# The first head's mask on ScalarE, Wout loads at other tiles, logit halves in one piece, and the first scores amid the value projections

## The chip, the cores and the metric

One core of a Trainium2 chip. The time is that of one execution on the device, in microseconds; lower is better. The core has TensorE (PE in the profile), VectorE (DVE), ScalarE (ACT), GpSimd (POOL) and SyncE (SP), each with a queue of its own that it works off in order. Semaphores tie them together. SP issues all DMAs of this kernel.

## What is computed

Graph attention over 2048 nodes of 256 features with eight heads, and a mixture of experts with two of eight chosen. What matters here is the attention:

```python
q = (x @ Wq).reshape(h, n, d)                 # k and v likewise; h = 8, n = 2048, d = 256
a = jnp.einsum('hnd,hmd->hnm', q, k) * scale
a = a + adj + adj
mask = adj == 0.0
a = jnp.where(mask, -1000000.0, a)
a = jnp.where(mask, 0.0, softmax(a))
out = jnp.einsum('hnm,hmd->hnd', a, v).transpose(1, 0, 2).reshape(n, h * d) @ Wout
x = x + out                                   # x was layer-normed ahead of the projections
x = x + experts(layernorm(x))
```

The bias of a logit is thus 2 adj, and a masked place must come out far below all others. Since the reshape to heads is a plain one, a head's 2048 rows come from 256 rows of x; the kernel works with a "position" order of keys (p, c, r) in which adj has to be read as (p, r, c).

## The kernel before, in words

Matmuls run in f16 pairs: each f32 operand is split into a hi part, which ScalarE copies, and a lo part, which VectorE makes by subtraction, and three matmuls give one product (helper `three`, lines 463 to 465). Weights are loaded in 13 pieces (`piece`, 8 of Wk and Wq, then Wv piece 0, the first Wout piece, Wv pieces 1 to 3) and four late pieces of Wout; `split_hi` (L709) and `split_lo` (L802) split them.

A head has these stages. `keys_queries`: 16 chunks (`KQ_BANKS`, four to six PSUM banks in turn). `values_out`: 16 chunks in the order `VO_ORDER` (v0 v1 v2 o0 v3 o1 v4 o2 v5 o3 v6 o4 v7 o5 o6 o7; an o chunk multiplies a v chunk by this head's Wout). Each chunk is 12 matmuls of 256 columns, then `copy_proj` (ScalarE, L677) and `split_proj` (VectorE, L860). Then 16 query tiles t: `scores` (24 matmuls of 512 columns into banks 0 to 3, in two halves), `bias_half` (VectorE, L874: logits = scores + 2 bias, with the running maximum; the second half is followed by negmax, L880), `exp_row` (ScalarE, L682, with the row sum), `probs_hi` (ScalarE, two halves, L697), `probs_lo` (VectorE, two halves, L893), `move_probs` (SP: four transposing DMAs into pT), `weigh` (32 matmuls, L560 and L562, two tiles behind the scores), `copy_out` (ScalarE, L704), `add_rows` (VectorE, L907 and L911, three tiles behind).

Head 0 and the last head are written out; heads 1 to 6 are one loop body. The next head's keys and queries are put between the last two weighings of a head. The last head also takes statistics of each finished row (in `add_rows`) and norms it (`second_norm`) for the experts.

The bias is made in head 0 only: `load_adj` brings a raw tile of adj (1 MB, two slots), `mask` (VectorE, L927) writes MASKED where adj is 0, `add_adj` (GpSimd, L437) adds the raw tile, `store_bias` writes the tile to DRAM, and later heads read it back (`load_bias`).

The order on every engine is that of the code. In head 0 before: scores(0) come first and wait for all splits of the keys and queries, among which stand mask(0) and mask(1); then the values. VectorE's step t is probs_lo(t-1), row_scale(t-1), first half of t, (in the last head second_norm(t-4)), add_rows(t-3), second half of t, mask(t+2), a Wout split for t = 4 to 7, the next head's row statistics at t = 4, their norm at t = 6, the xT split at t = 9. ScalarE's step t is a Wout split_hi, Exp(t), probs_hi(t) twice, copy_out(t-2). SP's step t is move_probs(t), store_bias(t+2), load_adj(t+4), and for t = 1 to 4 a load into the one Wout staging tile, which for t > 1 waits for the split of the piece before it.

## Time and profile before

| | |
|---|---|
| median of 3 runs | 1981.36 us (1981.05 to 1981.86) |
| the profiled execution | 1981.59 us, span of its instructions 1979.8 us |
| PE busy | 1873.4 us (95%) |
| DVE busy | 1208.0 us (61%) |
| ACT busy | 788.8 us (40%) |
| POOL busy | 135.9 us (7%) |
| mean granted clock of TensorE | 0.983 |

The profile is one execution. Shares of busy time are averages over stages: a head's tiles, its projections and the experts have limits of their own, so the timeline of one tile says more than the table. In the lists, "a <- b" means that a waited for b, and what b names is what ended the wait last. A busy time that is longer than an instruction's usual one is time in which it was held up.

### The profile page before, as it was taken

What the parts mean: (1) busy time and instruction counts of PE and PEld (TensorE: products, weight loads), DVE (VectorE), ACT (ScalarE), POOL (GpSimd) and SP (SyncE); (2) the same over time, 40 slices, a digit from 0 to 9 for tenths busy, and PEclk for the clock granted to TensorE, in tenths of its full rate; (3) what the DMA queues carried; (4) which work ended last, traced back from release to release, by engine and by line L of the source; (5) the groups of instructions that cost most, each with busy time, mean ns of one, the idle gap of its engine ahead of it and who ended that gap; (6) DMA issues with size and microseconds to landing.
All of it is one profiled execution on the core that took longest, in us unless ns stands there. A gap on an engine that the chain in (4) does not pass through costs nothing.

```text
span 1979.8 us, 32205 instructions
## 1 busy us (share of the span) xinstructions
PE 1873.4 (95%) x11473; PEld 1130.1 (57%) x11473; DVE 1208.0 (61%) x2102; ACT 788.8 (40%) x1014; POOL 135.9 (7%) x80
## 2 busy tenths in 40 slices
PE   6877799999999999999999999999999999887999
PEld 4533357555755566556655675557555764444666
DVE  6777974665466546665566546654665466667544
ACT  4423244444344435444444434443344343343322
POOL 2243320000000000000000000000000001113000
PEclk9988999999999999999999999999999999998999
DMA  8469881898279836985399719982798367752000
GB/s 284 129 187 244 236 211 44 204 209 205 55 170 212 200 81 148 214 197 128 86 222 205 176 45 214 211 202 57 172 211 204 78 144 171 171 131 88 12 11 22
DMA packets 578084, 306.33 MB, mean 155 GB/s; under 512 B 544116, under 2 KB 556422, under 8 KB 559494
## 3 DMA queue, kind: packets, MB, share of 16 engines
q1 hardware_dynamic: 577926, 304.18, 63.8%
q8 instruction: 104, 1.70, 0.3%
q14 instruction: 54, 0.44, 0.1%
HBM read 151.01 MB, written 18.87 MB: 86 GB/s over the span
## 4 chain that ended last, share of the span: by engine, by line
PE 78%; DVE 10%; issue 8%; ACT 2%; DMA 1%; SPq 1%; DVEq 0%; POOL 0%; ACTq 0%
PE psum L560 17%; PE psum L463 17%; PE psum L464 17%; PE psum L465 17%; PE psum L562 9%; DVE p_lo L893 3%; DVE logits L874 3%; ACT p_hi L697 1%; DMA adj_raw<-in_adj 1%; DVE bias L927 1%; DVE rows L911 1%; DVE out_sum L907 0%; SPq L341 0%; DVE stats L811 0%; ACT logits L682 0%
## 5 line engine op out<-in xcount | busy, mean ns | idle before, releaser
L560 PE MATMUL psum<-vo,pT 128*128 128x512 f16 x2048 | 678.6, 382 | 22.2 <-DMA pT<-p_lo 22.2
L893 DVE TENSOR_TENSOR p_lo<-logits,p_hi 128x1024 f16<-128x1024 f32 x256 | 344.2, 1380 | 369.2 <-ACT p_hi L697 344.5
L562 PE MATMUL psum<-vo,pT 128*128 128x256 f16 x2048 | 561.3, 274 | 0.0
L682 ACT ACTIVATE logits<-logits,negmax 128x2048 f32<-128x2048 f32 x128 | 256.2, 2002 | 721.1 <-DVE negmax L880 721.1
L463 PE MATMUL psum<-k_mem,q_mem 128*128 128x512 f16 x1024 | 392.0, 383 | 49.4 <-DVE max_a L874 19.2
L464 PE MATMUL psum<-k_mem,q_mem 128*128 128x512 f16 x1024 | 391.9, 383 | 0.0
L465 PE MATMUL psum<-k_mem,q_mem 128*128 128x512 f16 x1024 | 391.5, 382 | 0.0
L560 PEld LDWEIGHTS psum<-vo,pT 128*128 128x128 f16 x2048 | 201.5, 98 | 267.8 <-issue 30.0
L697 ACT ACTIVATE p_hi<-logits 128x1024 f16<-128x1024 f32 x256 | 257.3, 1049 | 47.3 <-ACT logits L682 22.1
L562 PEld LDWEIGHTS psum<-vo,pT 128*128 128x128 f16 x2048 | 201.4, 98 | 35.7
L463 PE MATMUL psum<-xT_hi,w_parts 128*128 128x256 f16 x768 | 211.1, 275 | 6.3 <-issue 4.9
L464 PE MATMUL psum<-xT_lo,w_parts 128*128 128x256 f16 x768 | 211.1, 275 | 0.0
L465 PE MATMUL psum<-xT_hi,w_parts 128*128 128x256 f16 x768 | 210.9, 275 | 0.0
L463 PEld LDWEIGHTS psum<-k_mem,q_mem 128*128 128x128 f16 x1024 | 100.8, 98 | 178.1 <-issue 63.8
L874 DVE CUSTOM_DVE_ANT_0 logits<-psum,bias 128x1024 f32<-128x1024 f32 x128 | 156.7, 1224 | 53.1 <-PE psum L465 25.4
L874 DVE CUSTOM_DVE_ANT_0 logits<-psum,bias,max_a 128x1024 f32<-128x1024 f32 x128 | 164.0, 1281 | 29.9 <-PE psum L465 27.3
L465 PEld LDWEIGHTS psum<-k_mem,q_mem 128*128 128x128 f16 x1024 | 101.0, 99 | 123.5 <-issue 4.6
L464 PEld LDWEIGHTS psum<-k_mem,q_mem 128*128 128x128 f16 x1024 | 100.9, 98 | 108.6 <-issue 3.8
L433 POOL TENSOR_TENSOR ln_r<-ln_v,minus_half 128x1 f32<-128x1 f32 (+1 forms) x24 | 14.4, 599 | 1376.6 <-DVE ln_v L819 1376.5
L437 POOL TENSOR_TENSOR bias<-bias,adj_raw 128x2048 f32<-128x2048 f32 x16 | 92.9, 5803 | 169.6 <-DVE bias L927 169.6
L907 DVE TENSOR_TENSOR out_sum<-psum,out_lo 128x256 f32<-128x256 f32 x128 | 53.8, 420 | 60.5 <-ACT out_lo L704 60.5
L778 ACT ACTIVATE adj_raw<-psum,b1T 128x512 f32<-128x512 f32 x64 | 44.0, 687 | 117.1 <-PE psum L465 116.1
(120 smaller groups left out, 1847.5 us busy)
## 6 DMA issues: line engine op xcount, KB each, us to landing
bias<-bias_tiles SPq DMA_DIRECT2D x112, 1024.0 KB, 4.8
adj_raw<-in_adj SPq DMA_DIRECT2D x16, 1024.0 KB, 7.6
bias_tiles<-bias SPq DMA_DIRECT2D x16, 1024.0 KB, 5.2
pT<-p_hi SPq DMA_TRANSPOSE x256, 3.4
pT<-p_lo SPq DMA_TRANSPOSE x256, 3.2
x_raw<-in_x SPq DMA_DIRECT2D x8, 256.0 KB, 2.7
rows<-in_x SPq DMA_DIRECT2D x2, 1024.0 KB, 15.2
logits<-in_L_ffn_w SPq DMA_DIRECT2D x8, 256.0 KB, 3.5
```

The lines of the kernel that those rows point to most:

```text
L437: nc.gpsimd.tensor_tensor(by_position(bias[:, t % 2]), by_position(bias[:, t % 2]), by_column(adj_raw[:, t % 2]), ALU.add).then_inc(bias_m ...
L463: nc.tensor.matmul(o, a_hi, b_hi, start=first, stop=False)
L464: nc.tensor.matmul(o, a_hi, b_lo, start=False, stop=False)
L465: return nc.tensor.matmul(o, a_lo, b_hi, start=False, stop=last)
L560: nc.tensor.matmul(o, pT[:, slot, 0, b], vo[:, b].rearrange("p a d -> p (a d)"), start=(b == 0), stop=False)
L562: mm = nc.tensor.matmul(o[:, D:2 * D], pT[:, slot, 1, b], vo[:, b, 0], start=False, stop=(b == NT - 1))
L682: nc.scalar.activation(logits[:, par], logits[:, par], ACT.Exp, bias=negmax[:, par:par + 1], scale=1.0, accum_out=rowsum[:, par:par + 1]). ...
L697: nc.scalar.activation(p_hi[:, cols], logits[:, t % 2, cols], ACT.Copy).then_inc(p_hi_ready, 1)
L778: nc.scalar.activation(hid[:, n % 2], bank(n % 2), ACT.Gelu, bias=b1T[:, n:n + 1], scale=1.0 / W_SCALE).then_inc(gelu_ready, 1)
L874: nc.vector.tensor_tensor_reduce(logits[:, par, cols], psum[:, 2 * half:2 * half + 2].rearrange("p b n -> p (b n)"), bias[:, par, cols], 2 ...
L893: nc.vector.tensor_tensor(p_lo[:, cols], logits[:, t % 2, cols], p_hi[:, cols], ALU.subtract).then_inc(p_lo_ready, 1)
L907: nc.vector.tensor_tensor(out_sum[:], bank(OUT0 + par)[:, 0:D], out_lo[:, par], ALU.add).then_inc(sums_made, 1)
```

## The change

- MASKED becomes -2^100. On ScalarE, `sign_adj` writes the sign of the raw tile into bias, `square_sign` squares it with a scale of 2^50 (2^100 where adj is not 0, else 0); on VectorE, `make_bias` adds MASKED and the raw tile in one pass. VectorE's mask and GpSimd's add go.
- These steps have other places: Sign(t+1) and Square(t+1) behind copy_out(t-2) in ScalarE's step t, make_bias(t+1) behind add_rows(t-3) in VectorE's. Tiles 0 and 1 are made amid the values.
- In all heads VectorE's two bias halves stand together, ahead of second_norm and add_rows, and probs_lo(t-1) stands ahead of both at every t.
- In all heads scores(0) and what hangs on it stand ahead of the seventh value chunk (`FIRST_AT = 6`) instead of ahead of the first. `VO_BANKS` and the waits are changed to fit.
- The three remaining Wv pieces are split at chunks 1, 3 and 5 instead of 2, 3 and 4. The late Wout pieces are loaded behind tiles 2, 5, 8 and 11 (before: 1 to 4) and split at tiles 4, 7, 10 and 13 (before: 4 to 7).
- SP stores tile t+1 and loads adj tile t+3 at its step t, and waits for the stores of one slot instead of both before it reads bias back.

```diff
--- before.py
+++ after.py
@@ -16,7 +16,7 @@
 W_SCALE = 64.0
 K_SCALE = 0.25
 Q_SCALE = 0.125
-MASKED = -1.0e30
+MASKED = -2.0 ** 100
 MAX_FLOOR = -1.0e6
 TINY = 1.0e-30
 EPS = 1e-5
@@ -127,7 +127,9 @@
         XT_BANK = 4
         X2_BANKS = (4, 5, 0, 1, 2, 3, 4, 5)
         KQ_BANKS = tuple((4, 5, 0, 1, 2, 3)[j % 6] for j in range(16))
-        VO_BANKS = (4, 5, 0, 1, 2, 3, 4, 5, 0, 1, 2, 3, 4, 5, 2, 3)
+        VO_BANKS = (2, 3, 0, 1, 4, 5, 4, 5, 0, 1, 2, 3, 4, 5, 2, 3)
+
+        FIRST_AT = 6
 
         VO_ORDER = [("v", 0), ("v", 1), ("v", 2), ("o", 0)]
         for later in range(3, C):
@@ -173,7 +175,8 @@
         sums_made = sem("sums_made")
         rows_added = sem("rows_added")
         adj_loaded = [sem(f"adj_loaded{i}") for i in range(2)]
-        mask_made = sem("mask_made")
+        adj_signed = sem("adj_signed")
+        adj_squared = sem("adj_squared")
         bias_made = sem("bias_made")
         bias_stored = [sem(f"bias_stored{i}") for i in range(2)]
         bias_loaded = [sem(f"bias_loaded{i}") for i in range(2)]
@@ -364,20 +367,18 @@
             sp.wait_ge(w_split, NW - 1)
             for t in range(NT):
                 if t >= NT - 2:
-                    if t == NT - 2:
-                        for k in range(2):
-                            sp.wait_ge(bias_stored[k], 8 * NT)
+                    sp.wait_ge(bias_stored[t % 2], 8 * NT)
+                    own_wait(sp)
                     load_bias(t, t + 2 - NT)
                 move_probs(t, t)
-                if t + 2 < NT:
-                    store_bias(t + 2)
-                if t + 4 < NT:
-                    load_adj(t + 4)
-                if 1 <= t <= NL:
-                    i = NW + t - 1
-                    if t > 1:
-                        sp.wait_ge(wo_split, t)
-                    src, st, _, _ = piece(i)
+                if 1 <= t < NT - 1:
+                    store_bias(t + 1)
+                if 1 <= t < NT - 3:
+                    load_adj(t + 3)
+                if t % 3 == 2 and t // 3 < NL:
+                    if t > 2:
+                        sp.wait_ge(wo_split, t // 3 + 1)
+                    src, st, _, _ = piece(NW + t // 3)
                     sp.dma_start(st, src).then_inc(wo_loaded, 16)
 
             with sp.Fori(1, H - 1) as h:
@@ -432,18 +433,8 @@
                 pool.wait_ge(ln_steps, base + 1)
                 nc.gpsimd.tensor_tensor(ln_r[:, cols], ln_v[:, cols], minus_half[:, cols], ALU.pow).then_inc(ln_steps, 1)
 
-            def add_adj(t):
-                pool.wait_ge(mask_made, t + 1)
-                nc.gpsimd.tensor_tensor(by_position(bias[:, t % 2]), by_position(bias[:, t % 2]),
-                                        by_column(adj_raw[:, t % 2]), ALU.add).then_inc(bias_made, 1)
-
             power(slice(0, 2), 0)
-            for t in range(7):
-                add_adj(t)
-            power(slice(0, 2), 6)
-            for t in range(7, NT):
-                add_adj(t)
-            with pool.Fori(2, H) as h:
+            with pool.Fori(1, H) as h:
                 power(slice(0, 2), 6 * h)
 
             for t in range(NT):
@@ -500,14 +491,16 @@
             def values_out(h, first):
                 pj = h * PJ + KQ
                 for j, (kind, c) in enumerate(VO_ORDER):
+                    if j == FIRST_AT:
+                        scores(h, 0)
                     b = VO_BANKS[j]
                     before = [i for i in range(j) if VO_BANKS[i] == b]
-                    if before:
+                    if b < 4 and j >= FIRST_AT and before[-1] < FIRST_AT:
+                        pe.wait_ge(logits_ready, h * (2 * NT) + b // 2 + 1)
+                    elif before:
                         pe.wait_ge(proj_split, pj + before[-1] + 1)
-                    elif b < 4:
-                        pe.wait_ge(logits_ready, h * (2 * NT) + b // 2 + 1)
                     else:
-                        pe.wait_ge(proj_split, pj)
+                        pe.wait_ge(proj_split, h * PJ + max(i for i in range(KQ) if KQ_BANKS[i] == b) + 1)
                     if kind == "v":
                         if first:
                             pe.wait_ge(w_split, WV_AT + c // 2 + 1)
@@ -533,7 +526,7 @@
                 rows_of = slice(t * P, (t + 1) * P)
                 for half in range(2):
                     if t == 0:
-                        pe.wait_ge(proj_split, h * PJ + KQ)
+                        pe.wait_ge(proj_split, h * PJ + KQ + 2 * (2 - half))
                     else:
                         pe.wait_ge(logits_ready, s2 - 1 + half)
                         if t == 1:
@@ -568,7 +561,6 @@
                 transpose_rows(X2_BANKS[g], x2_norm[:, 2 * g:2 * g + 2], 2 * H + 2 * g + 2)
 
             def head(h, first, last):
-                scores(h, 0)
                 values_out(h, first)
                 scores(h, 1)
                 for t in range(2, NT):
@@ -714,30 +706,57 @@
                 scale = wts_all[:, i // (2 * EQ):i // (2 * EQ) + 1] if i % 2 else W_SCALE
                 nc.scalar.activation(hi, st, ACT.Copy, scale=scale).then_inc(e_hi_ready, 1)
 
+            def sign_adj(t):
+
+                par = t % 2
+                act.wait_ge(adj_loaded[par], 16 * (t // 2 + 1))
+                if t >= 2:
+                    act.wait_ge(bias_stored[par], 16 * (t // 2))
+                    act.wait_ge(logits_ready, 2 * (t - 2) + 2)
+                else:
+                    act.wait_ge(w_split, 2 * t + 6)
+                own_wait(act)
+                nc.scalar.activation(by_position(bias[:, par]), by_column(adj_raw[:, par]), ACT.Sign).then_inc(adj_signed, 1)
+
+            def square_sign(t):
+
+                act.wait_ge(adj_signed, t + 1)
+                nc.scalar.activation(bias[:, t % 2], bias[:, t % 2], ACT.Square, scale=2.0 ** 50).then_inc(adj_squared, 1)
+
             def head(h, first, last):
-                for j in range(2):
+                for j in range(len(VO_ORDER)):
+                    if first and j in (1, 3, 5):
+                        split_hi(WV_AT + 2 + j // 2)
                     copy_proj(h, KQ + j)
-                exp_row(h, 0)
-                for j in range(2, len(VO_ORDER)):
-                    if first and j in (2, 3, 4):
-                        split_hi(WV_AT + j)
-                    copy_proj(h, KQ + j)
-                    if j == 5:
+                    if first and j == 1:
+                        sign_adj(0)
+                    if first and j == 2:
+                        square_sign(0)
+                    if j == FIRST_AT:
+                        exp_row(h, 0)
+                    if j == FIRST_AT + 2:
                         if first:
                             act.wait_ge(w_split, NW - 1)
                         probs_hi(h, 0, 0)
-                    if j == 7:
+                    if j == FIRST_AT + 4:
                         probs_hi(h, 0, 1)
+                    if first and j == FIRST_AT + 6:
+                        sign_adj(1)
+                    if first and j == FIRST_AT + 8:
+                        square_sign(1)
                 for t in range(1, NT):
                     if t == 9 and not last:
                         copy_xT(XT_BANK, xT_hi[:], h + 2)
-                    if first and 4 <= t < 4 + NL:
-                        split_hi(NW + t - 4)
+                    if first and t % 3 == 1 and 0 < t // 3 <= NL:
+                        split_hi(NW + t // 3 - 1)
                     exp_row(h, t)
                     for half in range(2):
                         probs_hi(h, t, half)
                     if t >= 2:
                         copy_out(h, t - 2)
+                    if first and t + 1 < NT:
+                        sign_adj(t + 1)
+                        square_sign(t + 1)
                 if last:
                     for g in range(6):
                         copy_x2T(g)
@@ -916,16 +935,12 @@
                     row_stats(rows[:, t], par, 2 * H + t + 1)
                     add_eps(slice(par, par + 1), 2 * H + t + 1)
 
-            def mask(t):
+            def make_bias(t):
+
                 par = t % 2
-                dve.wait_ge(adj_loaded[par], 16 * (t // 2 + 1))
-                if t >= 2:
-                    dve.wait_ge(bias_stored[par], 16 * (t // 2))
-                else:
-                    dve.wait_ge(w_split, 2 * t + 6)
-                own_wait(dve)
-                nc.vector.tensor_scalar(by_position(bias[:, par]), by_column(adj_raw[:, par]), 0.0, MASKED,
-                                        ALU.is_equal, ALU.mult).then_inc(mask_made, 1)
+                dve.wait_ge(adj_squared, t + 1)
+                nc.vector.scalar_tensor_tensor(by_position(bias[:, par]), by_position(bias[:, par]), MASKED,
+                                               by_column(adj_raw[:, par]), ALU.add, ALU.add).then_inc(bias_made, 1)
 
             def second_norm(t):
                 par = t % 2
@@ -933,40 +948,37 @@
                 normalise(x2_norm[:, t], rows[:, t], par, 6 * H + 6 * t + 6)
 
             def head(h, first, last):
-                for half in range(2):
-                    bias_half(h, 0, half, first)
                 for j in range(len(VO_ORDER)):
-                    if first and j in (2, 3, 4):
-                        split_lo(WV_AT + j)
-                    if first and j == 9:
-                        mask(2)
+                    if first and j in (1, 3, 5):
+                        split_lo(WV_AT + 2 + j // 2)
+                    if first and j == 4:
+                        make_bias(0)
+                    if j == FIRST_AT:
+                        for half in range(2):
+                            bias_half(h, 0, half, first)
                     split_proj(h, KQ + j)
-                    if j in (6, 8):
-                        probs_lo(h, 0, (j - 6) // 2)
+                    if j in (FIRST_AT + 4, FIRST_AT + 5):
+                        probs_lo(h, 0, j - FIRST_AT - 4)
+                if first:
+                    make_bias(1)
                 row_scale(h, 0)
-                for half in range(2):
-                    bias_half(h, 1, half, first)
-                if first:
-                    mask(3)
-                for t in range(2, NT):
-                    if t == 2:
-                        bias_half(h, 2, 0, first)
+                for t in range(1, NT):
+                    if t > 1:
+                        for half in range(2):
+                            probs_lo(h, t - 1, half)
+                        row_scale(h, t - 1)
                     for half in range(2):
-                        probs_lo(h, t - 1, half)
-                    row_scale(h, t - 1)
-                    if t > 2:
-                        bias_half(h, t, 0, first)
+                        bias_half(h, t, half, first)
                     if last and t >= 4:
                         second_norm(t - 4)
                     if t >= 3:
                         if first and t == 3:
                             dve.wait_ge(rows_loaded, 32)
                         add_rows(h, t - 3, last)
-                    bias_half(h, t, 1, first)
-                    if first and t + 2 < NT:
-                        mask(t + 2)
-                    if first and 4 <= t < 4 + NL:
-                        split_lo(NW + t - 4)
+                    if first and t + 1 < NT:
+                        make_bias(t + 1)
+                    if first and t % 3 == 1 and 0 < t // 3 <= NL:
+                        split_lo(NW + t // 3 - 1)
                     if not last:
                         if t == 4:
                             head_stats(h + 1)
@@ -995,8 +1007,6 @@
                 if j % 2 == 0:
                     split_lo(2 + j // 2)
                 split_proj(0, j)
-                if j in (11, 13):
-                    mask((j - 11) // 2)
             head(0, True, False)
             with dve.Fori(1, H - 1) as h:
                 head(h, False, False)
```

## Rows read from the trace of the kernel before

**Rows 1.** Windows: length, then busy us (instructions) per engine, clock, DMA; one middle stretch.

```profile
350.00:600.00 250.00, 248.87 (x1504) 146.97 (x1503) 146.42 (x267) 108.33 (x135) 1.39 (x2) 1.00 0.74 172
```

**Rows 2.** Waits of TensorE over the whole run: us in total, times, longest.

```profile
PE psum L560 <- DMA pT<-p_lo: 22.2, 4, 9.4
PE psum L463 <- DVE max_a L874: 19.2, 8, 3.6
PE psum L463 <- DVE q_mem L860: 8.4, 1, 8.4
```

**Rows 3.** Timeline of VectorE, first head: start us, duration us, instruction, idle before it.

```profile
108.67 1.28 DVE L874 CUSTOM_DVE_ANT_0 logits<-psum,bias,max_a 128x1024 f32<-128x1024 f32 x1
...
113.64 6.37 DVE L893 TENSOR_TENSOR p_lo<-logits,p_hi 128x1024 f16<-128x1024 f32 x2 [1.47 <-ACT p_hi L697]
...
122.46 1.28 DVE L874 CUSTOM_DVE_ANT_0 logits<-psum,bias,max_a 128x1024 f32<-128x1024 f32 x1
```

**Rows 4.** Timeline of VectorE: second half of tile 1; then the first head's last tile.

```profile
83.21 1.28 DVE L874 CUSTOM_DVE_ANT_0 logits<-psum,bias,max_a 128x1024 f32<-128x1024 f32 x1 [1.36 <-PE psum L465]
...
278.98 2.36 DVE L893 TENSOR_TENSOR p_lo<-logits,p_hi 128x1024 f16<-128x1024 f32 x2 [3.50 <-ACT p_hi L697]
...
281.63 1.22 DVE L874 CUSTOM_DVE_ANT_0 logits<-psum,bias 128x1024 f32<-128x1024 f32 x1
...
283.77 1.28 DVE L874 CUSTOM_DVE_ANT_0 logits<-psum,bias,max_a 128x1024 f32<-128x1024 f32 x1
```

**Rows 5.** Timeline of SP's DMA issues, first head.

```profile
109.09 0.43 SPq L320 DMA_DIRECT2D adj_raw<-in_adj  x1
127.13 0.38 SPq L381 DMA_DIRECT2D wo_stage<-in_L_gnn_Wout  x1
```

**Rows 6.** Timeline of VectorE: second halves, tiles 1, 14, 15 (head 1); 1, 15 (last).

```profile
348.39 1.28 DVE L874 CUSTOM_DVE_ANT_0 logits<-psum,bias,max_a 128x1024 f32<-128x1024 f32 x1 [1.36 <-PE psum L465]
...
478.57 1.28 DVE L874 CUSTOM_DVE_ANT_0 logits<-psum,bias,max_a 128x1024 f32<-128x1024 f32 x1 [0.27 <-PE psum L465]
...
488.95 1.28 DVE L874 CUSTOM_DVE_ANT_0 logits<-psum,bias,max_a 128x1024 f32<-128x1024 f32 x1 [0.36 <-PE psum L465]
...
1604.28 1.28 DVE L874 CUSTOM_DVE_ANT_0 logits<-psum,bias,max_a 128x1024 f32<-128x1024 f32 x1 [1.36 <-PE psum L465]
...
1770.78 1.28 DVE L874 CUSTOM_DVE_ANT_0 logits<-psum,bias,max_a 128x1024 f32<-128x1024 f32 x1
```

**Rows 7.** Timeline of VectorE and ScalarE, last head: norm to half; last copy, last sum.

```profile
1631.83 0.15 DVE L823 TENSOR_TENSOR ln_t<-ln_r 128x1 f32<-128x1 f32 x1
...
1635.36 1.28 DVE L874 CUSTOM_DVE_ANT_0 logits<-psum,bias,max_a 128x1024 f32<-128x1024 f32 x1
...
1788.86 0.39 ACT L704 ACTIVATE out_lo<-psum 128x256 f32<-128x256 f32 x1 [6.49 <-PE psum L562]
...
1790.48 0.42 DVE L907 TENSOR_TENSOR out_sum<-psum,out_lo 128x256 f32<-128x256 f32 x1
```

**Rows 8.** Timeline of ScalarE, first head, tile 3.

```profile
110.18 2.00 ACT L682 ACTIVATE logits<-logits,negmax 128x2048 f32<-128x2048 f32 x1 [9.29 <-DVE negmax L880]
...
112.41 2.00 ACT L697 ACTIVATE p_hi<-logits 128x1024 f16<-128x1024 f32 x2
114.32 0.36 ACT L704 ACTIVATE out_lo<-psum 128x256 f32<-128x256 f32 x1
114.59 1.05 ACT L709 ACTIVATE wo_hi<-wo_stage 128x1024 f16<-128x1024 f32 x1
```

**Rows 9.** Timeline of ScalarE: copy of the last chunk of keys and queries.

```profile
33.54 0.60 ACT L677 ACTIVATE q_mem<-psum 128x512 f16<-128x512 f32 x1 [0.71 <-PE psum L465]
```

**Rows 10.** Instructions by tile: ns min/median/max, first and last start, shapes.

```profile
L1042 DVE CAST pT<-adj_raw x64: 407/427/944, 1807.1 to 1973.8; 128x512 f16<-128x512 f32 x64
L927 DVE TENSOR_SCALAR bias<-adj_raw x16: 2027/2042/6130, 29.6 to 261.7; 128x2048 f32<-128x2048 f32 x16
...
L893 DVE TENSOR_TENSOR p_lo<-logits,p_hi x256: 1210/1224/5866, 67.4 to 1776.9; 128x1024 f16<-128x1024 f32 x128
```

## The prediction

> **What bounds the kernel now.** First its busy share in a middle stretch and the waits of TensorE, then the time lines of each engine. In the middle heads TensorE works 248.9 of 250 us [rows 1]: nothing that the change does there can be worth more than about a microsecond a head. TensorE's longest waits lie elsewhere: 22.2 us for the transposed probabilities, 19.2 us for the first logit half and 8.4 us before the very first scores [rows 2]. So the first and the last head are slow, and a query tile there costs what the ring VectorE, ScalarE, VectorE costs, not what TensorE costs.
>
> The first head: from second logit half to second logit half 13.79 us (108.67 to 122.46) [rows 3]. In that ring p_lo's two halves take 6.37 us, where a tile beside which GpSimd does nothing needs 2.36 [rows 3, 4]. GpSimd's add of the raw adjacency holds VectorE up for 4.0 us a tile. Four tiles are longer still, since SP stands from 109.09 to 127.13 before its second Wout load, waiting for a split that comes a tile later, and the transposes queue behind it [rows 5]. From tile 1 to tile 15 the stage takes 283.77 - 83.21 = 200.6 us [rows 4].
>
> The last head: 1770.78 - 1604.28 = 166.5 us for the same 14 steps, where head 1 takes 488.95 - 348.39 = 140.6 [rows 6]. Between the two logit halves stand the norm, the sums and the statistics: 1635.36 - 1631.83 = 3.5 us [rows 7]. They lie in the ring.
>
> **Part 1: bias halves ahead of sums and norms.** In the last head the 3.5 us move behind negmax. There VectorE waits for ScalarE: logit half to Exp 1.51 us, Exp to the first p_hi 2.23, p_hi to p_lo 1.23 [rows 3, 8], together 4.97, less 1.47 for the half and negmax themselves: 3.5 us of cover, just as much as moves into it. The ring is then 4.97 + 2.65 (p_lo to the first half, 278.98 to 281.63 [rows 4]) + 1.30 for one half behind another (my estimate from its 1.28 us) = 8.9 us, under TensorE's 10.4 (488.95 - 478.57 [rows 6]). TensorE becomes the bound. It would need 140.6 less the x transpose of the middle heads, about 1.1: 139.5, so 27.0 less up to the last logits. But today TensorE is ahead: from the last half (1770.78) to the copy behind the last weighing (1788.86 [rows 7]) it waits 1.3 us for that half and then has the x2 transposes and two weighings left. If it is the bound itself, a third weighing is left (5.2, half of 10.4) and the 1.3 are not waited: 3.9 back. And today the last row sum (1790.48) starts 1.2 us behind that copy's end, held up by a norm; that goes. Gain 27.0 - 3.9 + 1.2 = **24.3 us**. Bounds: 20 (the cover is exceeded, GpSimd's small adds fall on p_lo) to 26. In the middle heads the same reorder shortens a ring that is hidden under TensorE: nothing.
>
> **Part 2: the start.** The keys and queries end on TensorE at 33.5 us, and a chunk takes 1.31 us (0.60 of copy and 0.71 of waiting for TensorE [rows 9]), so 512 columns take 0.218 and a tile's 24 score matmuls 5.2. Sixteen value chunks (21.0) and two tiles' scores (10.4) would end at 64.9. New waits: v2 needs Wv piece 2, whose hi part ScalarE makes only behind the copy of v0, then VectorE its lo part at 1.22 (p_lo's form, [rows 10]): 37.8 instead of 36.1, 1.7 us. The first scores need the split of the fourth chunk, behind copy, Square(0), split_hi and split_lo of piece 3: 44.7 instead of 43.1, 1.6 us. The second half of scores(1) needs the last split: 0.3 us. VectorE then has make_bias(1) before tile 1: last split at 65.8, plus 2.2 and 0.35, then two halves: the second starts at 69.7. Today it starts at 83.2 [rows 4]. **-13.5 us**; with 2 us either way.
>
> **Part 3: the mask.** Removed per tile: VectorE's mask (2.04 us) [rows 10] and GpSimd's add with its 4.0 us of obstruction. Added: Sign and Square on ScalarE, one two-source pass on VectorE. What decides is the order. ScalarE runs Exp(t), both p_hi(t), copy_out, Sign(t+1), Square(t+1); VectorE runs half(t), sums, make_bias(t+1), p_lo(t), half(t+1). Behind make_bias's new wait are queued p_lo(t) and with it the transposes, and the logits of t+1, for which ScalarE's own next Exp waits. Everything stands in one ring. Its pieces: half to Exp 1.51; Exp to p_hi 2.23, p_hi to copy_out 1.91, copy_out to the next 0.27 [rows 3, 8]; Sign and Square at the 2.00 us of Exp, same 2048 elements, with 0.07 between, 4.07; hand-over 0.18; make_bias by the two-source row of 1024 elements (1.224, so 1.05 ns an element over 0.15 fixed) 2.30, in sequence 2.22; p_lo to the first half 2.65 [rows 4]; half behind half 1.30. Sum **16.3 us**, against 13.8. Fourteen steps: 228.2 against 200.6, **+27.6 us**, although the 200.6 hold the Wout stalls, which go (part 4).
>
> VectorE reads the raw tile with a step of eight elements in the new pass, ScalarE too. No row shows that in either. The mask reads it so today: 2.04 us, 0.92 ns an element, less than the 1.05 that a two-source pass has anyway [rows 10]; from that row I take no surcharge. Upper bound: the mask works at two elements a step (the unstrided cast does 512 in 0.427, so 0.54 ns each [rows 10]), and its step of two takes 1.85 ns where the cast's takes 1.08. If each strided step costs 1.85 ns in passes of one element a step too, make_bias takes 3.9 and Sign 3.9. ScalarE's lower bound is Copy's slope: 1.05 us for 1024 [rows 8], some 1.91 for 2048.
>
> The Trainium skill (SBUF — State Buffer, Door 1: The DMA port swizzle) says that a line of SBUF has 16 bytes, that full rate needs two hits in a line, and that each access to a new line pays. A step of eight f32 is 32 bytes, so by it every access pays; the slow mask agrees, and it leaves open how much one port alone pays. By that rule this change is slower; it is rival 1. The Trainium skill (ScalarE: Activation LUTs, What ACT_TABLE_LOAD costs) gives an ACTIVATE without pointer operands 186 ns + 0.833 ns an element, 1.89 us here; it bears on rival 2.
>
> **Part 4: Wout and what sits beside it.** Loads go out behind tiles 2, 5, 8 and 11 and the split that each waits for is a tile old: SP no longer stands. But four split_lo (1.14 in sequence, the last 0.6: 4.0 us) now lie between make_bias and p_lo, in the ring, and so do head 1's statistics, norm and xT split, some 3.8 us (the last head's like operations: 3.5 [rows 7]). Split_hi and the copies on ScalarE lie in its idle time before Exp. **+7.8 us.** SP also sends the first transposes only behind make_bias(1), store(1) and load(3), at about 69.6; behind 2 MB they land some 3 us late for p_hi(1): **+3** (0 to 5). Later loads are issued a ring and a half before their Sign. At tile 15 TensorE has idled about 8 us before the next keys, and starts at the lower of its clock levels: **+0.5**.
>
> **Part 5: scores amid the values in heads 1 to 7.** No new wait: eight chunks lie between the fourth chunk and its bank's next use, and TensorE is full there. 0.
>
> **Sum.** -13.5 + 27.6 + 7.8 + 3.0 + 0.5 - 24.3 = +1.1 us. The profiled execution took 1981.59 us (span 1979.8); the median of the runs is 1981.36. The sum against the first is 1982.7; less the 0.2 between the two it is **1982.5 us**. A large gain and a large loss that happen to be equal.
>
> **Rivals.** (1) *Strided passes pay on one port* (slower). Place: Sign and make_bias, both in the ring. Price 1.9 + 1.65 = 3.55 us a tile, 49.7 over 14, some 3 more at the start: 2035. It decides from 0.2 us a tile on. For it: the mask's 2.04 against about 1.26 unstrided [rows 10]. Against: two ports reading at once may disturb each other. One of the two passes alone would give 2005 to 2010. Chance 0.35, all its forms. (2) *All prices at their low end* (faster): Sign and Square at 1.91, 2.5 us less over the loop, and transposes in time, 3 less: 1977. Chance 0.2, with the doubt on my ring's small gaps in it. (3) *The ring isn't closed*: ScalarE's masks fit under VectorE's work and the tile costs TensorE's 10.4: 14 x 5.9 = 83 us less, 1900. The order of both queues speaks against it; 0.03. The forecast itself has 0.42.
>
> **How the numbers follow.** Measurable is about 0.2%, 4 us. Faster: rivals 2 and 3 and the forecast's lower tail, 0.25. Within: the rest of the forecast, 0.30. Slower: rival 1 and the upper tail, 0.45. The range takes rival 2 with its tail and rival 1: 1974 to 2037. The forecast alone has 1977 to 1990.
>
> **What the profile would show.** Second logit half of tile 1 at 69 to 71 us; tiles of the first head 16.3 us apart, 17.5 with a Wout split, with ScalarE never busy while VectorE works and the reverse; near 20 by rival 1, with Sign near 3.9 us; no SP gap before Wout loads; head 1 starting some 25 us later; last head 10.4 us a tile, TensorE without waits for logits there. The prediction is wrong if make_bias doesn't wait for ScalarE, or if the last head stays at 12.3.

## The result, and the profile after

The changed kernel takes 2040.13 us (median of 4 runs, 2039.58 to 2040.80) against 1981.48 us for the kernel before on the same chip: 1.0297 of before, 95% interval 1.0285 to 1.0309. The forecast was 1982.5 us, its range ended at 2037. What happened is rival 1, the strided passes, at its full price.

The profiled execution took 2040.8 us with a span of 2039.0 us, 59.2 us more than the span before (1979.8). The instructions of the two new passes by tile of memory (ns min/median/max, first and last start, shapes), to be held against the mask's row [rows 10]:

```profile
L719 ACT ACTIVATE bias<-adj_raw x16: 3879/3910/3947, 37.3 to 349.7; 128x2048 f32<-128x2048 f32 x16
L942 DVE SCALAR_TENSOR_TENSOR bias<-bias,adj_raw x16: 3841/3854/3881, 46.3 to 355.6; 128x2048 f32<-128x2048 f32 x16
```

Sign takes 3.91 us and the VectorE pass 3.85 us. The forecast had 2.00 and 2.30.

One ordinary tile of the first head. Timeline of VectorE, then of ScalarE (start us, duration us, instruction, idle before it and what ended it), which answer to [rows 3, 8]:

```profile
120.15 1.28 DVE L893 CUSTOM_DVE_ANT_0 logits<-psum,bias,max_a 128x1024 f32<-128x1024 f32 x1 [0.17 <-issue]
...
131.96 3.86 DVE L942 SCALAR_TENSOR_TENSOR bias<-bias,adj_raw 128x2048 f32<-128x2048 f32 x1 [9.22 <-ACT bias L724]
135.72 2.36 DVE L912 TENSOR_TENSOR p_lo<-logits,p_hi 128x1024 f16<-128x1024 f32 x2
...
139.78 1.28 DVE L893 CUSTOM_DVE_ANT_0 logits<-psum,bias,max_a 128x1024 f32<-128x1024 f32 x1 [0.17 <-issue]
```

```profile
121.67 2.00 ACT L674 ACTIVATE logits<-logits,negmax 128x2048 f32<-128x2048 f32 x1 [9.36 <-DVE negmax L899]
...
123.90 2.00 ACT L689 ACTIVATE p_hi<-logits 128x1024 f16<-128x1024 f32 x2
125.81 0.36 ACT L696 ACTIVATE out_lo<-psum 128x256 f32<-128x256 f32 x1
126.08 3.90 ACT L719 ACTIVATE bias<-adj_raw 128x2048 f32<-128x2048 f32 x1
130.01 1.91 ACT L724 ACTIVATE bias<-bias 128x2048 f32<-128x2048 f32 x1
```

Read the two idle times: VectorE stands 9.22 us until Square is done, ScalarE stands 9.36 us until VectorE has the next maximum. In this tile hardly anything but the sums runs beside the other engine. That is a closed ring: each of the two engines waits once a tile for the other's last result, so that their times add up. It is 139.78 - 120.15 = 19.63 us long. Before it was 13.79 us [rows 3]. p_lo's halves, on the other hand, are back at 2.36 us from 6.37, since GpSimd adds nothing here.

A middle stretch, beside [rows 1], and then the 14 steps of the first head (length, then busy us and instructions of TensorE's matmuls and weight loads, VectorE, ScalarE and GpSimd, then granted clock, DMA share and GB/s):

```profile
440.00:690.00 250.00, 248.59 (x1499) 146.47 (x1498) 150.30 (x274) 107.31 (x134) 1.38 (x2) 1.00 0.77 172
76.00:363.00 287.00, 179.43 (x788) 83.79 (x788) 144.69 (x181) 144.75 (x102) 1.71 (x1) 0.81 0.62 163
```

In the 287 us of the first head VectorE and ScalarE are each busy for half of the time, 144.7 us: two engines that take turns. TensorE's waits over the run, beside [rows 2]:

```profile
PE psum L454 <- DVE max_a L893: 97.3, 14, 9.2
...
PE psum L454 <- DVE max_b L893: 9.2, 1, 9.2
...
PE psum L553 <- DMA pT<-p_lo: 5.1, 1, 5.1
```

The wait for the first logit half has gone from 19.2 to 97.3 us (14 times, and once more, 9.2 us, put down to the second half: once a tile); the wait for transposes has gone from 22.2 to 5.1 us.

The marks between the stages, to be held against [rows 4, 6, 7] (timeline of VectorE; tile 1 and tile 15 of the first head, tile 1 of head 1, tiles 1, 14 and 15 of the last head, last sum):

```profile
76.58 1.28 DVE L893 CUSTOM_DVE_ANT_0 logits<-psum,bias,max_a 128x1024 f32<-128x1024 f32 x1 [0.17 <-issue]
...
363.40 1.28 DVE L893 CUSTOM_DVE_ANT_0 logits<-psum,bias,max_a 128x1024 f32<-128x1024 f32 x1 [0.17 <-issue]
...
430.81 1.28 DVE L893 CUSTOM_DVE_ANT_0 logits<-psum,bias,max_a 128x1024 f32<-128x1024 f32 x1 [1.36 <-PE psum L456]
...
1689.90 1.28 DVE L893 CUSTOM_DVE_ANT_0 logits<-psum,bias,max_a 128x1024 f32<-128x1024 f32 x1 [1.36 <-PE psum L456]
...
1819.64 1.28 DVE L893 CUSTOM_DVE_ANT_0 logits<-psum,bias,max_a 128x1024 f32<-128x1024 f32 x1 [1.36 <-PE psum L456]
...
1830.02 1.28 DVE L893 CUSTOM_DVE_ANT_0 logits<-psum,bias,max_a 128x1024 f32<-128x1024 f32 x1 [1.36 <-PE psum L456]
...
1849.73 0.42 DVE L926 TENSOR_TENSOR out_sum<-psum,out_lo 128x256 f32<-128x256 f32 x1
```

From them the 59.2 us can be accounted for stage by stage. The last column is the kernel of the first experiment, which is the change with both reads in order; it is used further down.

| stage, from mark to mark | before, us | after, us | difference | forecast | with reads in order, less before |
|---|---|---|---|---|---|
| up to tile 1 of the first head | 83.21 | 76.58 | -6.6 | -13.5 | -14.2 |
| its 14 steps to tile 15 | 200.56 | 286.82 | +86.3 | +38.4 | +36.1 |
| to tile 1 of head 1 | 64.62 | 67.41 | +2.8 | +0.5 | +1.6 |
| to tile 1 of the last head | 1255.89 | 1259.09 | +3.2 | 0 | +2.9 |
| to the last row sum | 186.20 | 159.83 | -26.4 | -24.3 | -26.4 |
| from there to the end | 189.3 | 189.3 | 0 | 0 | 0 |
| sum | | | +59.2 | +1.1 | 0.0 |

The 86.3 us of the 14 steps are 14 x 19.63 = 274.8, plus 7.7 for the six steps that hold a split, statistics, norm or the x transpose, plus 4.3 for the first step, in which ScalarE's p_hi waits 4.7 us for late transposes, less the 200.56 of before. The last head's steps are now 1830.02 - 1819.64 = 10.38 us, TensorE's own.

### The profile page after: what moved, and what is told of

Its sections match the earlier page's. It is cut to its first block, busy times and chain, and to the rows that moved or that the text cites. A ratio compares the mean times of both kernels' runs of the same rounds, so it can differ in the third digit from the quotient of the medians.

```text
span 2039.0 us, 32245 instructions
## 1 busy us (share of the span) xinstructions
PE 1888.7 (93%) x11473; PEld 1132.7 (56%) x11473; DVE 1192.8 (58%) x2102; ACT 879.0 (43%) x1046; POOL 44.0 (2%) x64
## 4 chain that ended last, share of the span: by engine, by line
PE 79%; DVE 2%; issue 1%; ACT 0%; POOL 0%; DVEq 0%; ACTq 0%
PE psum L553 19%; PE psum L454 17%; PE psum L456 17%; PE psum L455 17%; PE psum L555 10%; DVE pT L1054 0%; DVE pT L1052 0%; PE psum L462 0%; DVE q_mem L869 0%; DVE w_parts L827 0%; DVE logits L893 0%; DVE rows L930 0%; DVE p_lo L912 0%; DVE stats L830 0%; DVE out_sum L926 0%
## 5 line engine op out<-in xcount | busy, mean ns | idle before, releaser
L454 PE MATMUL psum<-k_mem,q_mem 128*128 128x512 f16 x1024 | 401.0, 392 | 102.1 <-DVE max_a L893 97.3
L912 DVE TENSOR_TENSOR p_lo<-logits,p_hi 128x1024 f16<-128x1024 f32 x256 | 302.7, 1221 | 231.8 <-ACT p_hi L689 230.4
L455 PE MATMUL psum<-k_mem,q_mem 128*128 128x512 f16 x1024 | 400.4, 391 | 0.0
L456 PE MATMUL psum<-k_mem,q_mem 128*128 128x512 f16 x1024 | 398.9, 390 | 0.0
L454 PEld LDWEIGHTS psum<-k_mem,q_mem 128*128 128x128 f16 x1024 | 102.5, 100 | 232.2 <-issue 121.6
L456 PEld LDWEIGHTS psum<-k_mem,q_mem 128*128 128x128 f16 x1024 | 102.9, 100 | 129.3 <-issue 14.9
L455 PEld LDWEIGHTS psum<-k_mem,q_mem 128*128 128x128 f16 x1024 | 102.4, 100 | 114.3 <-issue 11.9
L942 DVE SCALAR_TENSOR_TENSOR bias<-bias,adj_raw 128x2048 f32<-128x2048 f32 x16 | 61.7, 3854 | 135.7 <-ACT bias L724 135.7
L454 PEld LDWEIGHTS psum<-xT_hi,w_parts 128*128 128x128 f16 x768 | 76.0, 99 | 32.1 <-issue 19.0
```

The lines of the kernel that those rows point to most:

```text
L454: nc.tensor.matmul(o, a_hi, b_hi, start=first, stop=False)
L455: nc.tensor.matmul(o, a_hi, b_lo, start=False, stop=False)
L456: return nc.tensor.matmul(o, a_lo, b_hi, start=False, stop=last)
L912: nc.vector.tensor_tensor(p_lo[:, cols], logits[:, t % 2, cols], p_hi[:, cols], ALU.subtract).then_inc(p_lo_ready, 1)
L942: nc.vector.scalar_tensor_tensor(by_position(bias[:, par]), by_position(bias[:, par]), MASKED, by_column(adj_raw[:, par]), ALU.add, ALU.ad ...
```

## The experiments

All ratios are to the kernel before, run on the same chip, with 95% intervals; differences in us between two changed kernels that ran on different chips are good to about 1 us. The edits are shown in short, with comments that are mine. "Steps" are the 14 steps between the second logit halves of tiles 1 and 15 of the first head.

**Reads in order.** In both passes the raw adjacency is read straight through, so that the bias stands at other columns and the result is another; all else is the change.

```
- activation(by_position(bias), by_column(adj_raw), Sign)
+ activation(by_position(bias), by_position(adj_raw), Sign)
- scalar_tensor_tensor(..., by_column(adj_raw), add, add)
+ scalar_tensor_tensor(..., by_position(adj_raw), add, add)
```

> The changed kernel with both passes of the mask reading adjacency in its own order instead of one element in eight (the bias then stands at other columns, so the result is another; nothing else changes). Theory: the surcharge is the 32-byte step of the two reads, and the ring adds it in full. Sign goes from 3.9 to about 2.0 us (as Exp over the same 2048 elements), the VectorE pass from 3.86 to about 2.3 us, the ordinary tile of head 0 from 19.6 to about 16.2 us, the total from 2040 to about 1990 us (14 tiles and two passes at the start, 3.45 us each). Rival 'it is not the stride but the operation (Sign, or two operands in f32)': both stay at 3.9 us and the total at 2040.

1982.15 us, ratio 1.0008 (0.9998 to 1.0017). By tile of memory:

```profile
L719 ACT ACTIVATE bias<-adj_raw x16: 1892/1899/1912, 36.3 to 295.5; 128x2048 f32<-128x2048 f32 x16
L942 DVE SCALAR_TENSOR_TENSOR bias<-bias,adj_raw x16: 2283/2292/2293, 43.9 to 299.4; 128x2048 f32<-128x2048 f32 x16
```

Sign falls from 3.91 to 1.90 us and the VectorE pass from 3.85 to 2.29 us, together 3.57 us. Second halves of two ordinary tiles on VectorE's timeline of this run:

```profile
190.93 1.28 DVE L893 CUSTOM_DVE_ANT_0 logits<-psum,bias,max_a 128x1024 f32<-128x1024 f32 x1 [0.17 <-issue]
...
206.99 1.28 DVE L893 CUSTOM_DVE_ANT_0 logits<-psum,bias,max_a 128x1024 f32<-128x1024 f32 x1 [0.17 <-issue]
```

They are 16.06 us apart, and 19.63 - 3.57 = 16.06: the ring passes the price on in full. Nothing but two read patterns differs, and 58 us go by the medians (2040.13 - 1982.15). Between the two profiled executions it is 59.2: 50.2 in the steps, 7.6 at the start, which has two tiles' passes in it, 1.2 at the boundary to head 1, 0.3 in the middle heads. So the whole difference between the change and before is this price, and the rest of the change sums to zero. The expectation of 1990 was too high: its own 3.45 us for 14 tiles and two passes at the start come to 55 us, which is 1985.

**Which step costs.** The same passes with another step of the read in each tile, the writes in order (the bias again at other columns).

```
+ cs = (8, 8, 1, 2, 4, 8, 16, 32, 64, 1, 2, 4, 8, 16, 32, 64)
- by_column(adj_raw)
+ adj_raw.rearrange("p (r c) -> p c r", c=cs[t])
```

> The changed kernel with another step of the read in each tile of head 0: 8, 8, 1, 2, 4, 8, 16, 32, 64, 1, 2, 4, 8, 16, 32, 64 elements (4 to 256 bytes) in both passes, with writes in order throughout (the bias then stands at other columns). If the price is that of new lines of memory touched, each pass is at its low price (2.0 and 2.3 us) for small steps and rises to 3.9 us at 16 or 32 bytes and stays there; if it goes with the step, it rises on beyond 32 bytes; if any step but 1 pays, it is 3.9 us at 8 bytes already. The total says nothing.

The single execution took 2023.56 us. Timeline of ScalarE, tiles 2 to 8 (steps of 1, 2, 4, 8, 16, 32 and 64 elements of 4 bytes), then of VectorE, tiles 2 to 6:

```profile
86.36 1.89 ACT L720 ACTIVATE bias<-adj_raw 128x2048 f32<-128x2048 f32 x1
...
102.40 2.06 ACT L720 ACTIVATE bias<-adj_raw 128x2048 f32<-128x2048 f32 x1
...
118.62 3.88 ACT L720 ACTIVATE bias<-adj_raw 128x2048 f32<-128x2048 f32 x1
...
138.18 3.90 ACT L720 ACTIVATE bias<-adj_raw 128x2048 f32<-128x2048 f32 x1
...
160.68 3.65 ACT L720 ACTIVATE bias<-adj_raw 128x2048 f32<-128x2048 f32 x1
...
179.80 3.75 ACT L720 ACTIVATE bias<-adj_raw 128x2048 f32<-128x2048 f32 x1
...
200.54 3.74 ACT L720 ACTIVATE bias<-adj_raw 128x2048 f32<-128x2048 f32 x1
```

```profile
90.22 2.29 DVE L943 SCALAR_TENSOR_TENSOR bias<-bias,adj_raw 128x2048 f32<-128x2048 f32 x1 [12.62 <-ACT bias L725]
...
106.44 2.29 DVE L943 SCALAR_TENSOR_TENSOR bias<-bias,adj_raw 128x2048 f32<-128x2048 f32 x1 [8.47 <-ACT bias L725]
...
124.47 3.83 DVE L943 SCALAR_TENSOR_TENSOR bias<-bias,adj_raw 128x2048 f32<-128x2048 f32 x1 [9.19 <-ACT bias L725]
...
144.06 3.87 DVE L943 SCALAR_TENSOR_TENSOR bias<-bias,adj_raw 128x2048 f32<-128x2048 f32 x1 [9.22 <-ACT bias L725]
...
166.30 3.61 DVE L943 SCALAR_TENSOR_TENSOR bias<-bias,adj_raw 128x2048 f32<-128x2048 f32 x1 [8.97 <-ACT bias L725]
```

VectorE's tiles 7 and 8 take 3.69 us each, and tiles 9 to 15, with the same steps again, repeat all seven durations within 0.04 us on both engines.

The price comes in one jump between 8 and 16 bytes, on both engines, and does not grow behind it (a step of 12 bytes was not run). A step of 8 bytes is free on VectorE and costs 0.17 us on ScalarE. With the step in order the same operations are cheap, so it is no matter of the operation, and it is hardly one of how far the step reaches. The Trainium skill (SBUF — State Buffer, Door 1: The DMA port swizzle) has this shape: lines of 16 bytes, and full rate with two hits in each. The runs agree, but for the 0.17 us on ScalarE, and add the size: 1.57 us over 2048 elements, 0.77 ns each, on VectorE, and 2.01 us, 0.98 ns each, on ScalarE.

**The same on the mask of before.** The kernel before with the same list of steps in VectorE's compare and in GpSimd's addition (bias at other columns).

> The kernel before with another step of the read in each tile of head 0, as in the run on steps: 8, 8, 1, 2, 4, 8, 16, 32, 64, 1, 2, 4, 8, 16, 32, 64 elements, in VectorE's compare (one operand) and in GpSimd's addition (the bias then stands at other columns). If the one-operand compare pays for the step too, its 2.04 us at 32 bytes are already the dear price and it takes about 1.2 us at 4 and 8 bytes; if its 2.04 us are its own speed, all steps take the same. GpSimd's 5.5 us: unchanged if it does its own 2.7 ns an element; lower at small steps if it pays too.

The single execution took 1976.40 us. Timeline of VectorE, tiles 2 to 5 (steps of 1, 2, 4 and 8 elements):

```profile
70.85 1.22 DVE L932 TENSOR_SCALAR bias<-adj_raw 128x2048 f32<-128x2048 f32 x1
...
84.37 1.23 DVE L932 TENSOR_SCALAR bias<-adj_raw 128x2048 f32<-128x2048 f32 x1
...
94.28 2.10 DVE L932 TENSOR_SCALAR bias<-adj_raw 128x2048 f32<-128x2048 f32 x1
...
108.16 2.04 DVE L932 TENSOR_SCALAR bias<-adj_raw 128x2048 f32<-128x2048 f32 x1
```

So the 2.04 us of [rows 10] were a dear price already: in order the compare takes 1.22 us, 0.60 ns an element. Its surcharge is 0.82 us. If the compare works at two elements a step, as the prediction took it, that is 0.80 ns for each of 1024 steps, close to the 0.77 ns that a pass of one element a step pays on this engine. GpSimd's addition pays less in proportion: 4.5 us in order, 5.5 us at four and at eight elements.

**Only the mask as before.** The change with VectorE's compare and GpSimd's addition, two tiles ahead, in place of Sign, Square and the VectorE pass.

```
- sign_adj(t + 1); square_sign(t + 1)        # ScalarE
- make_bias(t + 1)                           # VectorE
+ mask(t + 2)                                # VectorE
+ add_adj(t)                                 # GpSimd
```

> The changed kernel with only the mask as before: VectorE's compare, GpSimd's addition, two tiles ahead. Halves ahead of sums, Wout loads and first scores amid the values stay as in the change. Theory: all of the loss is the mask's, and the other parts gain: head 0's tile about 12.8 us, start about 7 to 13 us earlier than before, last head 26 us shorter, total about 1930 to 1940 us. Rival 'the other parts lose in head 0 too (late transposes, the order of the loads)': tile at 14 us or over, total 1945 to 1955.

1960.74 us, ratio 0.9900 (0.9884 to 0.9917). The mask alone is thus worth 2040.13 - 1960.74 = 79.4 us of loss, and the other parts 20 us of gain. That is 21 us over the theory and 6 us over the rival: of the sum of gains a part had to be a loss, or absent. The last head is 26.4 us shorter, as expected; the start, expected 7 to 13 us earlier, is 2.4 us later; from tile 1 of head 1 to tile 1 of the last head it takes 8.0 us longer. The steps take 194.0 us, an ordinary one 14.02 us instead of the expected 12.8. In such a step (185.12 to 199.14 us) VectorE idles no longer than 0.5 us at a time, and p_lo's two halves, which start at 190.10, take 7.34 us beside GpSimd's addition. Timeline of VectorE and of GpSimd in tile 6, where head 1's norm stands beside the addition and p_lo, behind it, takes its usual 2.35:

```profile
157.40 2.03 DVE L928 TENSOR_SCALAR bias<-adj_raw 128x2048 f32<-128x2048 f32 x1
159.36 0.14 DVE L824 TENSOR_TENSOR ln_t<-ln_r 128x2 f32<-128x2 f32 x1
159.53 5.52 DVE L826 TENSOR_TENSOR ln_u<-ln_t,ln_v 128x2 f32<-128x2 f32 x1
```

```profile
159.51 5.52 POOL L438 TENSOR_TENSOR bias<-bias,adj_raw 128x2048 f32<-128x2048 f32 x1 [8.63 <-DVE bias L928]
```

An operation on two elements a partition lasts 5.52 us on VectorE, from the start to the end of GpSimd's addition. The next three runs take the parts singly.

**Halves ahead of sums, alone, on the kernel before.**

```
  bias_half(h, t, 0, first)
+ bias_half(h, t, 1, first)
  second_norm / add_rows
- bias_half(h, t, 1, first)
```

> The kernel before with one edit: both bias halves ahead of sums and norms in every head (mask, Wout and first scores as before). Theory of the prediction: the last head becomes about 24 to 26 us shorter, the middle heads 0 to 3 us longer in all, and head 0 gains nothing, as VectorE's whole sequence with the wait for GpSimd sets its tile at 13.8 to 14.0 us whatever its order: total 1955 to 1960 us. Rival 'the halves help head 0 too': 0.9 us a tile more, total 1942 to 1947 us.

1956.03 us, ratio 0.9872 (0.9856 to 0.9889), as the theory had it. The last head is 26.4 us shorter (1605.25 to the last sum at 1765.1), the steps of the first head 0.6 us longer, the boundary to head 1 1.5 us longer, the middle heads unchanged (1255.5 us).

**Wout loads alone, on the kernel before.**

```
- if 1 <= t <= NL:                  # loads behind tiles 1 to 4, splits at 4 to 7
+ if t % 3 == 2 and t // 3 < NL:    # loads behind 2, 5, 8, 11, splits at 4, 7, 10, 13
```

> The kernel before with only the Wout loads and their splits moved (loads behind tiles 2, 5, 8, 11, splits at 4, 7, 10, 13). Theory: four consecutive tiles of before took 17.3, 17.8, 18.5 and 15.2 us instead of 13.8 us, 13.7 us in all, and they are those that wait for a Wout piece and for what is queued behind it: most of it goes, total 1967 to 1972 us. Rival: these are other work of the tiles (split, statistics, norm) that stays wherever the loads stand: 1978 to 1981 us.

1972.56 us, ratio 0.9958 (0.9941 to 0.9975). The steps take 191.6 us, 9.0 less. The four long ones went from 17.3, 17.8, 18.5 and 15.2 to 14.8, 13.8, 15.4 and 14.7 us: SP's stall of [rows 5] is gone (it issues that load at 107.80 us, directly behind the adjacency load at 107.33), and what the splits, statistics and norms take themselves has stayed. The gain is a little under what was expected.

**First scores amid the values, alone, on the kernel before.**

```
+ FIRST_AT = 6
- scores(h, 0); values_out(h, first)
+ values_out(h, first)              # scores(h, 0) ahead of its seventh chunk
```

> The kernel before with one edit: the first scores of a head amid its values instead of ahead of them (with the banks, waits and early steps that belong to it); mask, Wout loads and the order of halves and sums as before. The kernel with all but the mask was at 0.9900 of before, the halves alone took 25.1 us off and the Wout loads alone 8.5 us, so if the parts add up this one costs (33.6 - 19.8) = 13.8 us: total about 1995 us, of it 1 to 2 us in each middle head and the rest in head 0. Rival 'the parts do not add up, and the first scores alone are near free': 1979 to 1985 us.

1992.26 us, ratio 1.0057 (1.0040 to 1.0073): slower, by 10.7 us where adding up gave 13.8. The start is 2.3 us later, and from tile 1 of head 1 to tile 1 of the last head it takes 7.9 us longer. At the start TensorE waits for a Wv split (waits from 30 to 87 us):

```profile
PE psum L465 <- DVE w_parts L804: 11.0, 1, 11.0
```

VectorE makes that split only at 41.68 us, behind the second compare (33.22, 6.14 us instead of 2.03), and takes 4.74 us for it instead of 1.22, both beside GpSimd's additions (31.06 to 37.50 and 39.44 to 45.34). In the kernel before the first scores stand in this place; in the change, where GpSimd adds nothing, this wait doesn't occur.

In the middle heads it is something else. Of these six intervals between heads the last takes 208.4 us in every kernel of this study; it is the one that leaves the loop over the middle heads. The five in which the loop goes round take 209.2 to 209.7 us before and 211.0 to 211.3 here. TensorE's waits from 490 to 700 us, one such head:

```profile
PE psum L465 <- DVE vT_lo L862: 1.8, 1, 1.8
PE psum L465 <- issue: 0.7, 1, 0.7
```

The same stretch of the kernel before:

```profile
PE psum L463 <- issue: 1.1, 1, 1.1
```

So by these lengths a turn of the loop costs about 1 us in the kernel before and 2.6 us here, and TensorE's waits (1.1 and 2.5 us) fit that. My reading, which no run has tried: with the scores first, TensorE has 5.2 us of work that waits for no new split while the others come round; without them it stands for the first split of the values. The three single runs come to -25.1 - 8.5 + 10.7 = -22.9 us; the kernel that has all three is at -19.8, and the 3.1 between them are not explained. In the change itself the turn costs 1.7 us (210.0 to 210.3 a head), 0.6 over before and not 1.6. Why it costs less beside the new mask has not been tried and stays open.

**The two ScalarE passes ahead of the exponentials.** The change, with Sign and Square of tile t+1 issued ahead of Exp of tile t.

```
+ sign_adj(t + 1); square_sign(t + 1)
  exp_row(h, t)
  probs_hi, copy_out
- sign_adj(t + 1); square_sign(t + 1)
```

> The changed kernel with Sign and Square of tile t+1 ahead of the exponentials of tile t on ScalarE instead of behind its copy out. Theory: the loss is that Sign, Square and the VectorE pass lie in one closed ring; here Sign and Square of t+1 run while VectorE is at the sums of tile t, so that the tile is set by ScalarE's own work, 3.9 + 1.9 + 2.0 + 1.9 + 0.3 = 10.0 us and its waits, or by TensorE's 10.4 us: tile about 10.5 to 11.5 us, total about 1910 to 1925 us, with both passes still at 3.9 us. Rival 'the engines' work is what counts, not the order': no more than 2 us a tile, total over 2010. Between the two, if adjacency or the stored bias comes too late by DMA: about 13 us a tile, total about 1950.

1924.61 us, ratio 0.9719 (0.9703 to 0.9735): 115.5 us under the change and faster than before, with every instruction of the change in it and both passes at 3.9 us. The steps take 173.4 instead of 286.8 us. Two lines moved on one engine were worth twice what the stride was. The total is inside the expectation, the mean step, 12.4 us, is over its 10.5 to 11.5: the shortest steps are at 10.35 us, TensorE's own, the others at 10.7 to 17. Waits of ScalarE for DMA from 76 to 249 us, and the window from 76 to 240 us:

```profile
ACT wo_hi L701 <- DMA wo_stage<-in_L_gnn_Wout: 9.4, 4, 3.0
ACT bias L719 <- DMA adj_raw<-in_adj: 9.3, 5, 3.5
```

```profile
76.00:240.00 164.00, 145.07 (x738) 73.62 (x737) 136.03 (x169) 134.61 (x95) 1.71 (x1) 0.95 1.02 266
```

The next to last number is the DMA share, 1.02: by it the engines that move data are never free.

**Loads earlier as well.** Besides, adjacency is loaded between the two pairs of transposes and Wout is split behind the exponentials.

```
  transposes of p_hi
+ load_adj(t + 3)
  transposes of p_lo
  store_bias(t + 1)
- load_adj(t + 3)
```

> The kernel with Sign and Square ahead of the exponentials, and besides: adjacency of tile t+3 is loaded between the two pairs of transposes instead of behind them and the stored bias, and Wout's split on ScalarE stands behind the exponentials. In the kernel with the passes ahead ScalarE waited 9.3 us for adjacency and 9.4 us for Wout in head 0. Theory: what is left over TensorE's 10.4 us a tile are these two waits, so 10 to 15 us go: total 1910 to 1915 us. Rival: the DMA queue is full in head 0 (its share was 0.96 to 1.0 over these tiles), so a load that comes earlier makes the transposes later: total stays at 1920 to 1926 us.

1924.30 us, ratio 0.9708 (0.9692 to 0.9724): no change, so the rival holds. TensorE's waits from 76 to 249 us in this kernel:

```profile
PE psum L553 <- DMA pT<-p_lo: 13.7, 6, 5.0
PE psum L454 <- DVE max_a L893: 5.8, 3, 2.6
```

In the kernel with the passes ahead they are these:

```profile
PE psum L454 <- DVE max_a L893: 16.6, 7, 4.0
PE psum L553 <- DMA pT<-p_lo: 5.0, 1, 5.0
```

The wait for logits has become a wait for transposes, and the sum is the same within 2.1 us (19.5 against 21.6). The DMA share of this window is 1.08. That the full queue is what made the gain nil is the reading that fits; no run has lightened the queue.

**Passes ahead and reads in order.** (The bias stands at other columns.)

> The kernel with Sign and Square ahead of the exponentials (1924.6 us), and besides both passes reading adjacency in its own order (the bias then stands at other columns). If the ring is open and the tile is now set by the DMA queue and TensorE, the 3.5 us a tile that these reads cost are hidden: the 14 steps of head 0 stay within 10 us of 173 us, the start gives 7 us, total 1908 to 1918 us. Rival 'the passes are still on the path': 14 steps become 30 to 50 us shorter, total 1870 to 1890 us.

1909.84 us, ratio 0.9641 (0.9625 to 0.9657). This is inside the expectation. The steps take 164.7 us, 8.6 less, the start 5.7 less. The stride that costs 58 us in the closed ring costs 14.8 us in the open one, and of the 3.57 us a tile 0.6 are still to be seen. ScalarE now waits 21.4 us for adjacency instead of 9.3, and 16.4 for Wout instead of 9.4, at a DMA share of 1.08: of the 50 us that the passes give back over 14 tiles, 19 go into waits for DMA. Still the steps are 8.6 us shorter, so the queue alone did not set them.

## Why the prediction was wrong

**The step that failed** stands in part 3, on the strided reads: the mask "reads it so today: 2.04 us, 0.92 ns an element, less than the 1.05 that a two-source pass has anyway [rows 10]; from that row I take no surcharge". The row does not say that. It is a pass that in order takes 1.22 us, 0.52 ns an element by the same reckoning (0.15 us fixed); its 0.92 holds the surcharge. Rows of two kinds of pass were compared by element, where the same kind in order would have been the measure. That measure was in the next sentence: the unstrided cast at 0.54 ns. The upper bound worked out from it, 1.85 ns a step and 3.9 us for each pass, was met within 0.05 us by both, and rival 1's 3.55 us a tile within 0.02 (3.57). The doubt that spoke against it, that two ports reading at once may disturb each other, had no row behind it; it is not what happened, since Sign, which reads one operand, pays as well. The page of the Trainium skill that was cited spoke for the price. Rival 1 deserved the better chance.

**With that one size put right the sum holds, in part by luck.** The kernel with its reads in order is the forecast's own case: forecast 1982.5, measured 1982.15 us. The stages miss by up to 3 us each and make up for each other, so an agreement within 0.4 us is luck, one within a few us is not. Point by point, against the last column of the table:

- Part 1, halves ahead: -24.3 forecast, -26.4 in the change and in the run of it alone. The mechanism is right: TensorE sets the last head, at 10.38 us a step. Up to the last logits it gives 166.5 - 140.1 = 26.4 us (27.0 forecast). The two terms for what follows, 3.9 back and 1.2 gained, did not show: from the last half to the last sum it takes 19.7 us in both kernels. That the middle heads gain nothing is right too (1255.5 us against 1255.9 in the run of it alone).
- Part 2, the start: -13.5 forecast, -14.2 with reads in order, -6.6 in the change. The difference of 7.6 us is two tiles' surcharge. Rival 1 allowed "some 3 more at the start" and was short by that; this is why the range ended 3 us too low. The run of the scores alone shows further that moving them earns nothing by itself (start 2.3 us later, with TensorE 11.0 us at the Wv split): the start's gain needs the new mask as well.
- Part 3, the ring: the mechanism was right, a closed ring through both engines. In order it measures 16.06 us against 16.3.
- Part 4: 7.8 for what lies in the ring, 7.7 measured; 3 for the first, late transposes, 4.1 to 4.3 measured. Both are close. The boundary to head 1 was put at 0.5 for TensorE's lower clock and measures 2.8. Over the steps of the first head the mean granted clock is 0.81 of full speed, and in the kernel with the passes ahead, where it is 0.95, the boundary costs 0.1 us; that would fit the clock. But the halves' new order alone, on the kernel before, costs 1.5 us there, so that the split of the 2.8 stays open.
- Part 5, 0 for the scores amid the values: wrong, 3.2 us, for lack of a look at what TensorE lives on at the turn of the loop. The text asked only whether a new wait arises on a bank.
- Rival 3, the ring open, stood at 1900 and did not occur; the run with the passes ahead shows that the ring opens by order alone. It ends at 1924.6 and not at 1900, with waits for DMA (9.3 and 9.4 us on ScalarE) and passes still at 3.9 us; with both at their price in order it is 1909.8.

**What was known and not asked.** The forecast found the ring, and with it that ScalarE idles 9 us a tile while VectorE waits for it. That Sign and Square need nothing from the tile's own logits, and so could stand ahead, follows from the same reading.

## What to carry to other kernels

Work that two engines hand to each other in one ring counts in full, and its place in the queue can be worth more than its duration: put what needs no result of this round ahead of what does (115 us here), and only then make it cheaper (58 us in the closed ring, 15 in the open). For a strided f32 read in a pass that has not been run before, compare with the same kind of pass in order, not with another kind by the element. In the two passes here 2048 elements took 3.6 to 3.9 us at every step from 16 bytes on; take that, for a pass that needs some 2 us in order, until a trace says otherwise. When parts of a change are costed, cost the one that only reorders work too: here it cost 10.7 us.

## What the runs showed of the hardware that was not expected

- The price of a strided f32 read is a jump between 8 and 16 bytes of step: 2048 elements in 1.89, 2.06, 3.88, 3.90, 3.65, 3.75 and 3.74 us on ScalarE for steps of 4, 8, 16, 32, 64, 128 and 256 bytes. It is dearest at 16 and 32 bytes and 0.2 us cheaper at 64.
- Two unlike engines end at nearly the same time for a strided access: 1.90 ns on ScalarE, 1.88 ns on VectorE with one element a step, and the compare takes 2.04 us, 1.99 ns for every two elements.
- While GpSimd's addition ran (5.52 us) VectorE held an operation on two elements for all of it, though one of the same kind just ahead had taken 0.14 us. A compare beside it took 6.14 us instead of 2.03.
